# Four graph layers on one core: counting edges in sorted stretches, gates applied out of PSUM, transposed one-hots made by ACT

## The edit

1. Counting. Since `dst` is sorted, the number of edges with a target below a given node is the place of a boundary. The histogram and the shift matmuls are gone. Every 250th target is loaded; VectorE counts for each node how many of these 200 lie below it; GpSimd gathers, per tile, the stretch of 250 targets that holds each node's boundary, and VectorE counts in it. The slots of the steps are gathered by an indirect DMA out of the codes (target and source in one integer), stored to DRAM in order, and turned by TensorE.
2. Gates. `gate_rows` holds the values ahead of tanh. ACT takes tanh by step, out of the loaded rows into two PSUM banks, and VectorE multiplies out of PSUM. The hidden matmuls work on 128 rows with zeroed weights in the other half, both halves in one bank.
3. Transposed one-hots of the one-head attention are made by ACT (abs, then relu), one group ahead, no longer by VectorE.

```diff
@@ sync
+            sp.dma_start(lasts_i[:, :], dst[0:E].rearrange("(o r e) -> o r e", o=1, e=LONG)[:, :, LONG - 1])
...
+            sp.wait_ge(codes, 1)
+            sp.dma_start(codes_flat.rearrange("(q p e) -> p q e", p=EQR, e=P), code_i).then_inc(codes_stored, 16)
+            sp.wait_ge(steps_known, 1)
+            ... step_table stored and read back as step_row, then the weights
-                sp.wait_ge(gate("gate"), 4 * m + 2 * b + 2)
+                sp.wait_ge(gate("biased"), 4 * m + 2 * b + 2)
                 sp.dma_start(gate_rows[...], space.gates[b])
@@ gpsimd
+            pool.indirect_dma_start(out=tile_rows_i, in_=targets_flat, in_offset=(tile_at))
+            for part, (lo, hi) in enumerate(PARTS):
+                pool.wait_ge(places_ready, part + 2)
+                for t in range(lo, hi):
+                    pool.indirect_dma_start(out=long_rows[t // HALF][:, t % HALF, :], in_=targets_flat, in_offset=(long_i[:, t:t + 1]))
+            pool.wait_ge(codes_stored, 16)
+            pool.wait_ge(steps_known, 1)
+            for q in range(QS):
+                pool.indirect_dma_start(out=slot_codes[:, q, :], in_=codes_flat, in_offset=(step_out[:, 1, q:q + 1]))
             pool.wait_ge(*n0.at("stored", 16 * PAIRS))
             pool.wait_ge(slots_ready, 1)
             gather_rounds(g0, table_gcn, D, 4, fours)
@@ scalar, attention_phase
+                target_onehots(0, False)
                 if heads > 1:
-                    target_onehots(0, False)
...
                     scales(0, 0)
+                    target_onehots(1, True)
...
+                    if heads == 1 and after > 1:
+                        target_onehots(g + 2, True)
@@ scalar, the third layer
-            def gate_tanh(m, b, j, space):
-                act.wait_ge(gate("biased"), 2 * n + j + 1)
-                nc.scalar.activation(space.gates[b][:, 2 * j:2 * j + 2, :], space.gates[b][:, 2 * j:2 * j + 2, :], ACT.Tanh, scale=0.5)
+            def slot_gates(it, q, reused=True):
+                act.wait_ge(gate(f"gates{q}"), 64 * it + 64)
+                for a in range(2):
+                    if reused:
+                        act.wait_ge(gate("gated"), ROUND * it + 4 * q + 2 * a - 2)
+                    k = 4 * q + 2 * a
+                    nc.scalar.activation(banks[TANH_BANKS[a]], gate_in[:, k:k + 2, :], ACT.Tanh, scale=0.5).then_inc(gate("tanh"), 1)
...
-                    gate_tanh(EARLY // 2 + it, b, 0, late_space)
+                    slot_gates(it, 2 * b + 1)
                     four_onehots(4 * it + 4 + 2 * b, 2 * b, True)
                     ... silu of the next block
-                    gate_tanh(EARLY // 2 + it, b, 1, late_space)
+                    slot_gates(it + b, 2 * b + 2 - 4 * b)
                     four_onehots(4 * it + 5 + 2 * b, 2 * b + 1, True)
@@ tensor
-            (codes turned, histogram matmuls, shift pairs)
+            nc.tensor.matmul(banks[0][:, 0:LONGS], ones[0:1, :], lasts_f[:, :], start=True, stop=True)
+            nc.tensor.matmul(banks[1][:, 0:NT], tile_ones, ident[0:NT, 0:NT], start=True, stop=True)
+            node_products(n0, w_b, D, "h", ("row",))
+            for a in range(2):
+                nc.tensor.matmul(banks[0][:, 0:NT], up[:, a, :], before[:, a:a + NT], start=a == 0, stop=a == 1)
+            (slots turned: 4 transposes of src_f, 4 of dloc_f)
...
-                    nc.tensor.matmul(HID_BANKS[h][:, r, :], w_rbf[half, h * P:(h + 1) * P], space.cols[b][half, :],
+                    nc.tensor.matmul(HID_BANKS[h][:, r, :], w_rbf[:, r, h * P:(h + 1) * P], space.cols[b],
@@ vector
+            for part, (lo, hi) in enumerate(PARTS):
+                node_places(part, lo, hi)     # 4 x (compare 128 x 7*200, sum, 2 small), ahead of the statistics
             dve.wait_ge(x_in, 32)
             norm_stats(seq, X, n0)
+            ... tile starts, steps_known
+            node_counts(0)                    # compare 128 x 7*250 and sum, twice per half
+            node_counts(1)
+            dve.wait_ge(spread, 4)
+            seq.done(nc.vector.tensor_tensor(tb[:, CNT, :], banks[0][:, 0:NT], before[:, 0:NT], ALU.subtract))
+            ... degrees; slots decoded: 3 operations of 104 x 512, 12 of 104 x 128
             dve.wait_ge(dinv_ready, 1)
             ... acc scaled by dinv, 26 tiles
-            rounds(dve, shift_pair, PAIRS)
+            seq.done(nc.vector.tensor_copy(srcI[:, :], banks[6][:, 0:STEPS]))
             dve.sem_inc(slots_ready, 1)
...
-                    if heads == 1:
-                        dve.wait_ge(*ph.at("dloc_in", 16 * (g + 1)))
-                        nc.vector.tensor_scalar(onehot_T, dloc_T, iota_col[:, 0:1], None, ALU.is_equal)
...
-                    dve.wait_ge(gate(f"gates{q}"), 64 * (it + 1))
-                        nc.vector.scalar_tensor_tensor(out=r, in0=gate_in[:, 4 * q + k, :], scalar=1.0, in1=r,
+                        if k % 2 == 0:
+                            dve.wait_ge(gate("tanh"), 8 * it + 2 * q + k // 2 + 1)
+                        gates = banks[TANH_BANKS[k // 2]][:, k % 2 * D:(k % 2 + 1) * D]
+                        nc.vector.scalar_tensor_tensor(out=r, in0=gates, scalar=1.0, in1=r,
                                                        op0=ALU.add, op1=ALU.mult)
```

More of the change, by code:

```diff
@@ L34 @@
 EC = EQR * QS
-EW = EC + ECOLS + 1
-HB = 7
-HROUNDS = EC // (2 * HB)
+LONG = 250
+LONGS = E // LONG
+PARTS = ((0, 7), (7, 13), (13, 20), (20, NT))
+HALF = 13
 BLOCK = 4 * P
@@ L200, in gnn_four_layers @@
+        step_out = Q[0:ROWS, 6332:6332 + 2 * QS].bitcast(I32).rearrange("p (a q) -> p a q", a=2)
+        long_f = Q[:, 6340:6340 + NT]
+        long_i = Q[:, 6366:6366 + NT].bitcast(I32)
+        node_id = Q[:, 6392:6392 + NT]
+        before = Q[:, 6418:6418 + NT + 1]
+        found = Q[:, 6446:6446 + NT]
+        tile_lo = Q[0:NT, 6472:6473]
+        tile_f = Q[0:NT, 6473:6475]
+        tile_at = Q[0:NT, 6475:6476].bitcast(I32)
         Hf = H[:, :, :].rearrange("p t c -> p (t c)")
+        HTf_pre = HT[:, :, :, :].rearrange("p t b n -> p (t b n)")[:, 5120:5120 + 3 * QS * P]
@@ L209, in gnn_four_layers @@
[L209 to L213, removed]
+        code_i = Hf[0:EQR, 1024:1536].bitcast(I32).rearrange("p (q e) -> p q e", q=QS)
+        lasts_i = Hf[0:1, 1536:1536 + LONGS].bitcast(I32)
+        lasts_f = Hf[0:1, 1736:1736 + LONGS]
@@ new lines, in gnn_four_layers @@
+        tile_rows_i = Hf[0:NT, 1936:1936 + LONG].bitcast(I32)
+        tile_ones = Hf[0:NT, 2186:2186 + P]
+        less = Hf[:, 2336:2336 + 7 * LONG]
+        up = Hf[:, 4100:4100 + 2 * P].rearrange("p (a n) -> p a n", a=2)
+        slot_dst = HTf_pre[0:ROWS, 0:QS * P].bitcast(I32).rearrange("p (q e) -> p q e", q=QS)
+        slot_src = HTf_pre[0:ROWS, QS * P:2 * QS * P].bitcast(I32).rearrange("p (q e) -> p q e", q=QS)
+        src_f = HTf_pre[0:ROWS, 2 * QS * P:3 * QS * P].rearrange("p (q e) -> p q e", q=QS)
@@ L216, in gnn_four_layers @@
+        indic = Hf[0:ROWS, 5136:5136 + 2 * QS * NT].rearrange("p (a q n) -> p a q n", a=2, q=QS)
+        diff = Hf[:, 5344:5344 + P]
+        att_vec = Hf[:, 5472:5472 + 4 * D].rearrange("p (v d) -> p v d", v=4)
+        att_tmp = Hf[:, 6496:6496 + D]
         SG = ROUND * P
@@ L266, in gnn_four_layers @@
         codes = sem("codes")
[L267 to L272, removed]
+        codes_stored = sem("codes_stored")
+        lasts_in = sem("lasts_in")
+        spread_in = sem("spread_in")
+        spread = sem("spread")
+        places_ready = sem("places_ready")
+        rows_in = sem("rows_in")
+        node_rows_in = [sem("node_rows_in0"), sem("node_rows_in1")]
+        slots_T = sem("slots_T")
         deg_ready = sem("deg_ready")
         dinv_ready = sem("dinv_ready")
-        tiles_known = sem("tiles_known")
         steps_known = sem("steps_known")
@@ L343, in gnn_four_layers @@
         eight |= {k: STEPS for k in ("mm", "added")}
-        eight |= {k: ROUNDS for k in ("as_tr", "linked", "joined", "back", "turned", "small", "old", "rho", "rho_mm", "rescale",
+        eight |= {k: ROUNDS for k in ("as_tr", "far", "linked", "joined", "back", "turned", "small", "old", "rho", "rho_mm", "rescale",
                                       "own_col", "ad_sum")}
@@ L440, in _ @@
         def _(sp):
-            sp.wait_ge(pads_set, 4)
+            with nc.allow_non_contiguous_dma(reason="every 250th target"):
+                sp.dma_start(lasts_i[:, :], dst[0:E].rearrange("(o r e) -> o r e", o=1, e=LONG)[:, :, LONG - 1]).then_inc(lasts_in, 16)
+            sp.wait_ge(pads_set, 5)
             whole = (E // P // EQR) * EQR * P
@@ L458, in _ @@
             sp.dma_start(w_b[:, :, :], blocks(g1_w)).then_inc(weights_in, 16)
[L459 to L475, removed]
             def rbf_load(m, b, space, reused):
@@ L508, in _ @@
             sp.dma_start(step_row[:, :, :], step_table.rearrange("(o a) s -> o a s", o=1)).then_inc(steps_in, 16)
-            sp.dma_start(jB[:, :], step_table[0:1, :].broadcast_to([P, STEPS])).then_inc(steps_in, 16)
```

(157 more changed lines are left out.)

159 lines of the change are left out of this document (60 added, 99 removed).

## The program it belongs to

```python
h = relu(layernorm(x)); x = x + L0(h)   # GCN, then one-head attention (GAT), both with self loops
h = relu(layernorm(x)); x = x + L1(h)   # edge gates
h = relu(layernorm(x)); x = x + L2(h)   # messages and an update, layer norm
h = relu(layernorm(x)); x = x + L3(h)   # attention with 8 heads, layer norm
# L0, first half:
deg = segment_sum(ones, dst) + 1; dinv = rsqrt(deg)
agg = segment_sum((x @ W1)[src] * dinv[src] * dinv[dst], dst)
# L0, second half: softmax over the edges of a target of leaky_relu(as[src] + ad[dst])
agg = segment_sum(alpha * (x @ W2)[src], dst)
# L1
gate = sigmoid(silu(edge_attr @ W1 + b1) @ W2 + b2)          # 50000 x 256
aggr = segment_sum(gate * h[src], dst)
h + silu(concat(h, aggr) @ U1 + c1) @ U2 + c2
```

## Baseline

| | us |
|---|---|
| median of 3 runs | 3337.71 |
| the profiled execution, its own time | 3339.99 |
| its span in the trace | 3337.9 |
| busy: PE / DVE / ACT / POOL | 2454.6 / 2304.8 / 1424.9 / 2139.5 |
| row statistics of the first layer ready | 29.67 |
| two transposes of a tile (PE, busy) | 0.67 |
| scaling of 26 tiles by `dinv` (DVE), from 125.68 on | 8.76 |
| gathers between 800 and 1250 us (one-head attention) | 347 |

### One profiled run, no edit

How to read it: one execution, slowest core, us unless ns; L and a number is a source line. 1 busy time by engine, 2 the same in 40 slices (tenths; PEclk the granted TensorE clock), 3 DMA queues, 4 the chain that set the end, 5 groups by cost and what they waited for, 6 DMA issues and landing times. The chain is left out here.

```text
span 3337.9 us, 56075 instructions
## 1 busy us (share of the span) xinstructions
PE 2454.6 (74%) x10702; PEld 1722.5 (52%) x10703; DVE 2304.8 (69%) x7150; ACT 1424.9 (43%) x2917; POOL 2139.5 (64%) x2233
## 2 busy tenths in 40 slices
PE   4679999983656566488888888888888737666771
PEld 3446666652434344366666677666666524444440
DVE  8766666653666667766666654777777638888888
ACT  2112222222333333666666545444444536555551
POOL 0067777737777774677777704777775367777764
PEclk9789999996777877699999999999999967778775
DMA  3145555544444444488888813444444034444441
GB/s 94 47 127 175 172 172 167 173 113 120 129 127 127 127 127 85 158 263 261 262 264 263 231 13 127 131 130 127 128 127 97 30 116 139 136 135 136 134 80 39
DMA packets 239478, 467.91 MB, mean 140 GB/s; under 512 B 50380, under 2 KB 150243, under 8 KB 239332
## 3 DMA queue, kind: packets, MB, share of 16 engines
q0 software_dynamic: 99840, 274.68, 30.4%
q1 hardware_dynamic: 139492, 191.79, 17.0%
HBM read 394.00 MB, written 72.28 MB: 140 GB/s over the span
## 5 line engine op out<-in xcount | busy, mean ns | idle before, releaser
L1736 DVE TENSOR_TENSOR acc<-acc,psum 128x256 f32 (+2 forms) x2080 | 875.1, 421 | 385.4 <-PE psum L1202 260.1
L1202 PE MATMUL psum<-G,onehot 128*128 128x256 f32 x2496 | 773.5, 405 | 147.1 <-DVE acc L1736 125.4
L1202 PEld LDWEIGHTS psum<-G,onehot 128*128 128x128 f32 x2496 | 429.1, 191 | 379.0 <-DVE acc L1736 282.3
L701 POOL DMA_INDIRECT G<-table_gcn,srcI x416 | 394.4, 948 | 306.6 <-DVEq L1692 176.7
L701 POOL DMA_INDIRECT G<-table_msg,srcI x416 | 395.7, 951 | 172.4 <-issue 87.1
L701 POOL DMA_INDIRECT G<-table_gate,srcI x416 | 407.1, 979 | 146.4 <-issue 90.9
L1499 PE MATMUL psum<-Q,H 128*128 x832 | 213.6, 403 | 32.6 <-ACT H L1049 32.4
L1069 ACT ACTIVATE G<-G 128x1024 f32<-128x1024 f32 x104 | 109.9, 1057 | 268.3 <-DVE G L2223 268.3
L896 ACT ACTIVATE HT<-HT 128x512 f32<-128x512 f32 x104 | 65.5, 630 | 367.2 <-DVE HT L1745 367.2
L1234 PE MATMUL psum<-w_gate,HT 128*128 128x256 f32 x832 | 219.3, 387 | 0.0
L1356 PE MATMUL psum<-G,onehot 128*128 128x258 f32 (+1 forms) x576 | 208.5, 504 | 5.5 <-DVE acc L1736 2.4
(11 more groups left out here) (321 smaller groups left out, 5122.8 us busy)
## 6 DMA issues: line engine op xcount, KB each, us to landing
H<-gate_rows SPq DMA_DIRECT2D x416, 128.0 KB
gate_rows<-HT SPq DMA_DIRECT2D x52, 512.0 KB, 3.4
HT<-dloc_rows SPq DMA_DIRECT2D x52, 512.0 KB
gate_rows<-Q SPq DMA_DIRECT2D x46, 512.0 KB, 3.5
H<-dloc_rows SPq DMA_DIRECT2D x26, 512.0 KB
HT<-in_edge_attr SPq DMA_DIRECT2D x52, 128.0 KB
G<-table_gcn,srcI POOLq DMA_INDIRECT x416
G<-table_gate,srcI POOLq DMA_INDIRECT x416
```

The lines of the kernel that those rows point to most:

```text
L701: pool.indirect_dma_start(out=places[b][:, k, 0:width], out_offset=None, in_=table, in_offset=bass.IndirectOffsetOnAxis(ap=srcI[:, step:st ...
L1202: nc.tensor.matmul(banks[4 + k % 2][:, 0:D], onehot[:, k, :], G[:, k, 0:D], start=True, stop=True).then_inc(ph("mm"), 1)
L1736: nc.vector.tensor_tensor(acc[:, bass.ds(reg, 1), 0:width], acc[:, bass.ds(reg, 1), 0:width], banks[sums_in[k % len(sums_in)]][:, 0:width] ...
```

## On the chip

The edit cost 1.9% of the run time.

The changed kernel takes 3402.47 us (median of 4 runs, 3396.09 to 3406.15) against 3338.34 before: a ratio of 1.0186, with a 95% interval of 1.0163 to 1.0209. It is 64 us slower, where 80 us faster had been forecast. The profiled execution took 3406.1 us, its span is 3404.0.

The account below looks back on a forecast made before the run. The prediction took GpSimd's successive indirect gathers, about 1.25 us times 416, to pace the gather stages, with the set-up before them. Set-up, one-head attention and gates gave 3338 - 62 - 14 - 4 = 3258 us, range 3228 to 3292.

Parts of the forecast that it names:

- ACT has room: Third layer (L1): tanh moves there because ACT has room; with gates through PSUM counted as 4 us gained.
- way to the other side: Slower case: tanh behind one-hots stalls gated steps 0.2 us, padded matmuls cost 40, set-up wins 40; about 3380 us, slower 0.04.
- The one-head attention: Moving transposed one-hots from VectorE to ACT speeds this stage's gathers: 18 us at most, 14 counted.
- The 45 ns a gather: One-head attention: time each of 416 gathers gets back once ACT makes the transposed one-hots, 18 us at most.
- The set-up: Before the first gather: without histogram and shift pairs, it comes near 118 us instead of 180.42, a gain of about 62.
- a tile of the products: Set-up: alone a tile needs about 2.4 us, 1.91 of it matmuls; 26 tiles take some 62, running from 34 to 96.
- The padded hidden matmuls: Layers one and three: zero-padded matmuls cost TensorE about as much as the row-half pairs with their slower following matmul.
- Gates through PSUM: Third layer: may trim the 31 ns by which its gathers exceed the first layer's; 4 us counted.

## Review

### Why the prediction was wrong

**The main cause.** The change made the kernel 64 us slower because tanh, moved from the blocks to the steps of L1, was queued on ACT behind one-hots that wait for TensorE's sums. ACT so became part of the loop that paces L1: VectorE's gated rows wait for tanh, TensorE's sums for the additions between those rows, the one-hots for the sums, and the next tanh stands behind the one-hots. The layer's gathers, first to last, went from 542.7 to 648.1 us, and 7.0 us more passed behind them. With tanh alone put back to the blocks, ahead of the store, the gathers took 545.4 us and the kernel 3316.63; with tanh by step but only one quarter (4 steps) earlier in ACT's queue, the same work otherwise, 558.1, the kernel 3316.38; with tanh left at its place but written to SBUF instead of PSUM, 654.3, the kernel 3405.64. It is the order in the queue, not PSUM and not the amount of work, that accounts for about 90 of the 105 us. Smaller losses are 37.5 us around the one-head attention and 12.7 us from a stall in the last stage, which the prediction did not know of; against them stand 86.8 us gained in the set-up.

**"ACT has room."** This is the step that failed. The prediction moved tanh to L1 at no cost, and counted 4 us gained, because ACT had room there: it was busy for 215 of 350 us in L1 before, and the rest was read as free. Busy time says nothing of where the new work can start. ACT idled 2.45 us for the sums of a quarter with the next quarter's tanh queued behind that wait, and VectorE waited 202 us in all for tanh. The prediction had this very mechanism as its way to the other side, at 0.2 us per step; measured are 105.4 / 416 = 0.25. It left it out of the sum, and gave all ways to a slower kernel a chance of 0.04. That its other side, "about 3380 us", lies near the measured 3402 is luck: its own terms (83 us of stalls, 40 for the padded matmuls, 40 won in the set-up) add up to 3421, the padded matmuls cost next to nothing, and the set-up won 87. The question that would have settled it from the code: what must ACT have waited for before it reaches this tanh, and does that depend on the tanh before?

**The one-head attention: 14 us gained were forecast, 37 were lost.** The first half was right: the prediction blamed VectorE's transposed one-hot, 716 ns per group of 16 steps, for the slow gathers, and with it gone the gathers into the buffer Q fell from 1006 to 948 ns on the mean of the whole stage; with it put back alone they were at 1005. All gathers of the stage took 413.5 us of GpSimd before and 397.4 after, so 16 us were freed. (The 45 ns a gather behind the forecast is near the mean over all three buffers, 995 against 948; the row that it names, into Q alone, gives 61.) The Trainium skill, page "SBUF — State Buffer", section "SBUF: two separate sides", has a rule for this: VectorE and GpSimd share a port pair, and a VectorE operation in a two-port mode keeps GpSimd from writing descriptors. The trace is in line with it, 16.1 / 26 = 0.62 us of gather time per group against the 0.72 of the operation; that the operation runs in such a mode no run here shows.

But the gather stopped being the limit. On ACT the one-hots took two passes of 2.0 us, behind 6.5 us of scaling, so TensorE waited up to 5.7 us in a group and VectorE's sums up to 6.8, and a group of 16 steps went from 538.9 / 26 = 20.7 to 556.2 / 26 = 21.4 us. The attention's gathers grew by 17.3 us, and since the sums now trailed them, the gap behind grew by 20.2. With the one-hots alone put back on VectorE, 33 us returned and the kernel took 3370.87 us. TensorE's mean granted clock in this stage went from 0.75 to 0.70, and was 0.76 with the one-hots put back; its busy time was 304.6, 334.5 and 304.7 us. What part of the loss runs through the clock was not told apart. The term failed because it priced what left VectorE and not the chain that the work joined. The Trainium skill, page "Perfetto Trace Analysis", section "Optimizing Scalar/DVE Operations", says that offloading from VectorE to ScalarE may make sense if VectorE is saturated. Here VectorE was busy 335 of the 539 us of that stretch, so it was not, and the kernel lost.

**The set-up: forecast 62 us, measured 87.** The mechanism was right, the size was off in one term: a tile of the products was put at 2.4 us, from 1.91 us for its four matmul instructions in one row of the trace before. That trace has two durations for them, 13 tiles at 1.9 to 2.1 us and 13 at 1.03 to 1.07. Two of its rows, and one of after:

```profile
68.16 1.03 PE L1162 MATMUL psum<-w_b,pair_space 128*128 128x256 f32 x4
...
77.39 1.92 PE L1162 MATMUL psum<-w_b,pair_space 128*128 128x256 f32 x4
```

```profile
69.00 1.03 PE L1187 MATMUL psum<-w_b,pair_space 128*128 128x256 f32 x4
```

Around the 1.92 the granted clock is 0.50 (1.2 GHz), around the 1.03 it is 1.00 (2.4 GHz); for the row that the prediction took, at 42.36 us, the profile gives 1.00 too, and what slowed it is not shown. Alone nearly all tiles had the shorter duration, and a tile took 1.4 to 1.5 us (ACT's copies of the products start at 68.76, 70.16 and 71.63 us), so the products ended at 74 us, not at the 96 forecast. The first gather went out at 93.6 us instead of 180.4, waiting for the stores. With tanh by block and VectorE's transposed one-hots both put back, the kernel took 3263.64 us, a ratio to before of 0.9778, so 79 of the 87 us last to the end.

**The padded hidden matmuls: right.** Working on 128 rows, half of them zeroed, was forecast to cost TensorE about nothing. The GCN stage, with 52 blocks of them, went from 523.4 to 519.5 us, and L1 with 46 blocks took 545.4 against 542.7 once tanh was put back. TensorE was busy a little more, 492.6 us of the GCN stage against 483.3, but it did not pace it.

**Gates through PSUM: right about the gathers, of no use.** Reading the gates out of PSUM was to trim the 31 ns by which an L1 gather exceeded one of the first layer, for 4 us in all. The L1 gathers did lose their excess, 979 to 944 ns, and waited instead. With VectorE reading the gates from SBUF again they were at 983 ns (tanh by block) and 1001 (tanh by step).

### To carry to other kernels

Before moving work to an engine with idle time, write down its queue for one turn of the loop, and ask what each item waits for: work behind a wait on the consumer's result closes a loop, however little of the engine is busy. Keep work that feeds a loop ahead of work that waits for the loop's result; here one quarter earlier took the layer's gathers from 648 to 558 us and the kernel from 3402 to 3316. And price a move at its destination, as the chain that it joins there, and not only by what it frees at its source.

### What had not been expected of the hardware

A small scan of VectorE stood still for 18 us while GpSimd added a bias to 26 tiles of X. Timeline of after, VectorE and then GpSimd:

```profile
3267.70 0.42 DVE L1867 TENSOR_TENSOR_SCAN Q<-Q 1x136 f32<-1x136 f32 x1
3268.05 18.35 DVE L1868 TENSOR_TENSOR_SCAN Q<-Q 1x136 f32<-1x136 f32 x1
3286.33 1.18 DVE L1958 TENSOR_TENSOR Q<-Q,psum 128x1024 f32<-128x1024 f32 x1
```

```profile
3268.39 17.71 POOL L777 TENSOR_TENSOR X<-X,b_add 128x256 f32 x26
```

In the kernel before the same scan ran during the same additions, 0.89 us long, and the 26 additions took longer:

```profile
3216.66 0.89 DVE L1878 TENSOR_TENSOR_SCAN Q<-Q 1x136 f32<-1x136 f32 x1
```

```profile
3214.97 19.41 POOL L747 TENSOR_TENSOR X<-X,b_add 128x256 f32 x26
```

The kernel with tanh put back to the blocks shows the stall too (18.34 us), the other four kernels do not (0.89 us each). Where it occurs, the stretch from the last gather to the end is 136.6 and 137.0 us; elsewhere 122.9 to 125.1: some 13 us, decided by timing. In both stalls the scan starts 0.33 to 0.34 us before the first addition; in the five other profiles it starts 1.0 to 2.4 us after it. The Trainium skill, page "SBUF — State Buffer", section "SBUF: two separate sides", says of a VectorE instruction with two inputs in SBUF and a GpSimd one that reads SBUF that whichever starts first has their shared port for its whole instruction, and the other blocks. The trace fits that only in part: by its start times the scan came first and stood all the same, and through a whole row of 26 instructions. No run took the additions away, so that the port is the reason is argued and not shown.
